# The values' products of two groups of heads in one PSUM bank's rows

## What was changed

Two groups of four heads (a pair) now share the rows of PV. Each head slot of the value tile is 48 columns wide: the values of the even group's head at column 0, those of the odd group's at column 32, each followed by a column of ones, zeros between. The even group's weights are columns 0 to 31, the odd group's 16 to 47, so its values fall into rows 16 to 24 of the same 32 rows; the accumulation runs over eight steps. PV is copied out, transposed and divided twice a batch instead of four times, a round on 32 sums and 256 products per partition instead of 16 and 128. The columns of wq and wk are permuted on loading to keep the order of the heads. In the lists, "ot" stands after steps 0 and 8, "xt" and "kp" come one step later and "v" one step earlier, and the statistics move.

```diff
+PAIR = 2
+PAIRS = H // (HG * PAIR)
+SHARE = 32 // PAIR
+def values_of(tile, t, g, j):
+    return tile[:, t, g // PAIR, j, SHARE * (g % PAIR):SHARE * (g % PAIR) + 32]
+def store_values(tile):
+    return tile[:].rearrange("p t a j (s c) -> p (t a j) s c", c=SHARE)[:, :, 0::2, 0:DH]
+def values_in(bank):
+    return bank[:].rearrange("p t (a s e) -> p (t a) s e", s=PAIR, e=DH)
 class Early:
...
         self.kt, self.qt = (sb(n, [P, T, P], F32R) for n in ("kt", "qt"))
-        self.va = sb("va", [P, T, H, 32])
+        self.va = sb("va", [P, T, PAIRS, HG, 32 + SHARE])
         self.norm = (sb("st", [P, T, 6]), sb("mv", [P, T, 2]), sb("ve", [P, T]), sb("rs", [P, T, 1]))
...
             own.settle()
-            own.step(nc.gpsimd.memset(early.va[:, :, :, DH:DH + 1], 1.0))
+            for k in range(PAIR):
+                own.step(nc.gpsimd.memset(early.va[:, :, :, :, 32 * k + DH:32 * k + DH + 1], 1.0))
             own.settle()
...
                     act.wait_ge(first_v.sem, 1)
-                    nc.scalar.activation(early.va[:, :, :, 0:DH], Z[:].rearrange("p t (h e) -> p t h e", h=H),
-                                         ACT.Copy)
+                    nc.scalar.activation(store_values(early.va), values_in(Z), ACT.Copy)
...
 SMALL = [
-    [("ot", -1, 3)], [("xt", 1, 0)], [("kp", 1, 0)], [],
-    [("qp", 1, 0)], [("nm", 0, 2)], [("ot", 0, 0)], [("v", 1, 0)],
-    [("ft", -1, 0), ("ot", 0, 1)], [("g", -1, 0)], [("g", -1, 1)], [("g", -1, 2)],
-    [("g", -1, 3), ("ot", 0, 2)], [("y", -1, 0)], [("y", -1, 1)], [("y", -1, 2), ("y", -1, 3)]]
+    [("ot", -1, 1)], [], [("xt", 1, 0)], [("kp", 1, 0)],
+    [("qp", 1, 0)], [("nm", 0, 2)], [("v", 1, 0)], [],
+    [("ft", -1, 0), ("ot", 0, 0)], [("g", -1, 0)], [("g", -1, 1)], [("g", -1, 2)],
+    [("g", -1, 3)], [("y", -1, 0)], [("y", -1, 1)], [("y", -1, 2), ("y", -1, 3)]]
 FOR_ACT = ("v",)
-STATS_NEXT = {7: (0, 1), 9: (2, 3), 11: ()}
-STATS_LAST = {3: (0, 1), 5: (2, 3), 6: ()}
+STATS_NEXT = {6: (0, 1), 7: (2, 3), 14: ()}
+STATS_LAST = {4: (0, 1), 5: (2, 3), 6: ()}
 LAST_MLP = ("ft", "g", "y")
...
         nr = [sb(f"nr{k}", [32, P], F32R) for k in range(2)]
-        va = [early.va, sb("va1", [P, T, H, 32])]
+        va = [early.va, sb("va1", [P, T, PAIRS, HG, 32 + SHARE])]
         pr = [sb(f"pr{k}", [P, HG, N]) for k in range(2)]
         oTs = [sb(f"oTs{k}", [P, T, P]) for k in range(2)]
-        rden = sb("rden", [P, T, HG, 1])
+        rden = sb("rden", [P, T, PAIR * HG, 1])
         osum = sb("osum", [P, T, D])
...
         pv_mm = sig("pv_mm", STEPS)
-        pv_out = sig("pv_out", GRP)
-        per = {"st": UNITS, "mx": UNITS, "kp": 1, "qp": 1, "ot": GRP, "nm": GRP, "ft": 1, "g": FT, "y": T, "xt": 1,
+        pv_out = sig("pv_out", PAIRS)
+        per = {"st": UNITS, "mx": UNITS, "kp": 1, "qp": 1, "ot": PAIRS, "nm": GRP, "ft": 1, "g": FT, "y": T, "xt": 1,
                "v": 1}
...
-                    pool.wait_ge(used["ot"].sem, prv.at(used["ot"], GRP))
+                    pool.wait_ge(used["ot"].sem, prv.at(used["ot"], PAIRS))
                     nc.gpsimd.tensor_tensor(xf[:], osum[:], xx[prv.parity][:], ALU.add).then_inc(xf_ready.sem, 1)
...
             own.settle()
-            own.step(nc.gpsimd.memset(va[1][:, :, :, DH:DH + 1], 1.0))
+            for k in range(PAIR):
+                own.step(nc.gpsimd.memset(va[1][:, :, :, :, 32 * k + DH:32 * k + DH + 1], 1.0))
             own.settle()
...
                 elif name == "v":
-                    nc.scalar.activation(va[p][:, :, :, 0:DH], m[:].rearrange("p t (h e) -> p t h e", h=H),
-                                         ACT.Copy).then_inc(used["v"].sem, 1)
+                    nc.scalar.activation(store_values(va[p]), values_in(m), ACT.Copy).then_inc(used["v"].sem, 1)
                 elif name == "g":
...
                 nc.scalar.activation(pr[k % 2][:, j], bank[:].rearrange("p a b -> p (a b)"),
                                      ACT.Exp, scale=SM_SCALE).then_inc(used["st"].sem, 1)
-            def weights_out(B, g):
+            def weights_out(B, n):
                 if B.exists:
-                    act.wait_ge(pv_mm.sem, B.at(pv_mm, T * (g + 1)))
-                    nc.scalar.activation(oTs[g % 2][:], PV[:], ACT.Copy).then_inc(pv_out.sem, 1)
+                    act.wait_ge(pv_mm.sem, B.at(pv_mm, PAIR * T * (n + 1)))
+                    nc.scalar.activation(oTs[n % 2][:], PV[:], ACT.Copy).then_inc(pv_out.sem, 1)
             def batch_steps(B):
                 for k in range(STEPS):
                     for j in range(HG):
                         exponential(B, k, j)
                         if j == 1 and k == 0:
-                            weights_out(B + -1, GRP - 1)
-                        elif j == 1 and k % T == 0:
-                            weights_out(B, k // T - 1)
+                            weights_out(B + -1, PAIRS - 1)
+                        elif j == 1 and k % (PAIR * T) == 0:
+                            weights_out(B, k // (PAIR * T) - 1)
                         if j == 1:
                             for name, rel, n in MID.get(k, []):
                                 small(B, rel, name, n)
...
                     if n == 0 and not C.first:
                         dve.wait_ge(xf_ready.sem, C.at(xf_ready, 0))
-                    o = m[:].rearrange("p t (j r) -> p t j r", j=HG)
+                    o = m[:].rearrange("p t (j r) -> p t j r", r=SHARE)
                     own.step(nc.vector.reciprocal(rden[:], o[:, :, :, DH:DH + 1]))
                     own.settle()
                     nc.vector.tensor_tensor(
-                        osum[:, :, n * HG * DH:(n + 1) * HG * DH].rearrange("p t (j e) -> p t j e", j=HG),
-                        o[:, :, :, 0:DH], rden[:].broadcast_to([P, T, HG, DH]), ALU.mult).then_inc(used["ot"].sem, 1)
+                        osum[:, :, n * (D // PAIRS):(n + 1) * (D // PAIRS)].rearrange("p t (j e) -> p t j e", e=DH),
+                        o[:, :, :, 0:DH], rden[:].broadcast_to([P, T, PAIR * HG, DH]),
+                        ALU.mult).then_inc(used["ot"].sem, 1)
                 elif name == "y":
                     dve.wait_ge(made["y"].sem, C.at(made["y"], n + 1))
                     dve.wait_ge(xfb_ready.sem, C.at(xfb_ready, 1))
...
                     return
                 g, kt = k // T, k % T
                 pe.wait_ge(used["st"].sem, B.at(used["st"], HG * (k + 1)))
-                if kt == 0:
+                if k % (PAIR * T) == 0:
                     if g == 0 and not B.first:
                         pe.wait_ge(used["v"].sem, B.at(used["v"], 1))
                     if g > 0 or not B.first:
-                        pe.wait_ge(pv_out.sem, B.at(pv_out, g))
+                        pe.wait_ge(pv_out.sem, B.at(pv_out, g // PAIR))
                 for j in range(HG):
-                    mm = pe.matmul(flat(PV)[rows_of(j)], va[B.parity][:, kt, g * HG + j], pr[k % 2][:, j],
-                                   start=(kt == 0), stop=(kt == T - 1), skip_group_check=True)
+                    mm = pe.matmul(flat(PV)[rows_of(j)], values_of(va[B.parity], kt, g, j), pr[k % 2][:, j],
+                                   start=(k % (PAIR * T) == 0), stop=((k + 1) % (PAIR * T) == 0),
+                                   skip_group_check=True)
                 mm.then_inc(pv_mm.sem, 1)
             def batch_steps(B):
...
+    def by_group(w):
+        return np.asarray(w).reshape(D, PAIRS, HG, PAIR, DH).transpose(0, 1, 3, 2, 4).reshape(D, D)
     f = np.float32
...
         "wv": inputs["L1_attn_wv"],
-        "wq1": inputs["L1_attn_wq"], "wk": inputs["L1_attn_wk"],
+        "wq1": by_group(inputs["L1_attn_wq"]), "wk": by_group(inputs["L1_attn_wk"]),
         "theta_t": rows(theta), "c_pos_t": np.broadcast_to(pos[:, :, None], (P, T, P)),
```

## What the kernel has to compute

```python
x = x + 0.5 * _L1_ffn_ref(_layernorm(x, axis=-1), ...)
x = x + _L1_attn_ref(_layernorm(x, axis=-1), ...)
x = x + 0.5 * _L1_ffn_ref(_layernorm(x, axis=-1), ...)

def _L1_attn_ref(x, ln_scale, ln_bias, wq, wk, wv):        # x [16, 512, 128]
    h, hd = 16, 8
    xn = _layernorm(x, ln_scale, ln_bias)
    q, k, v = (xn @ w).reshape(bs, sl, h, hd).transpose(0, 2, 1, 3)   # for wq, wk, wv
    scores = jnp.einsum('bhid,bhjd->bhij', q, k)
    probs = jax.nn.softmax(scores / jnp.sqrt(128.0), axis=-1)
    out = jnp.einsum('bhij,bhjd->bhid', probs, v)
    return out.transpose(0, 2, 1, 3).reshape(bs, sl, -1) + xn

def _L1_ffn_ref(x, w1, b1, w2, b2):                         # width 512
    h = jax.nn.relu(jnp.einsum('bsd,dw->bsw', x, w1) + b1)
    return jnp.einsum('bsw,wd->bsd', h, w2) + b2
```

## The kernel as it stood

| | |
|---|---|
| time, median of 3 runs | 1980.31 us (1979.03 to 1980.67) |
| the profiled execution | 1978.75 us, span 1976.9 us |
| busy over the span: TensorE, VectorE, ScalarE, GpSimd | 96%, 78%, 60%, 34% |
| granted TensorE clock, whole span | 0.99 |
| exponentials, ScalarE, 128x512 | 1024, mean 609 ns |
| strips fetched for keys / queries, issue to landing, median | 3.1 / 3.4 us |

### Its profile

The page is one execution under the profiler, slowest core; times in us unless marked ns, Lnnn a source line. Parts: engine busy times, 40 slices in busy tenths (PEclk is TensorE's granted clock), DMA queues, the critical chain, the costliest instruction groups (busy, mean ns, idle before and its releaser), DMA issues. The chain is left out here.

```text
span 1976.9 us, 34600 instructions
## 1 busy us (share of the span) xinstructions
PE 1889.2 (96%) x12468; PEld 1308.3 (66%) x12468; DVE 1542.2 (78%) x3888; ACT 1179.2 (60%) x2210; POOL 670.7 (34%) x766
## 2 busy tenths in 40 slices
PE   2999999999999999999999979999999999999997
PEld 2888888888888888888888834444444444444443
DVE  5777776677767766776677679999999999999991
ACT  3344444444444444444444438888888888888884
POOL 2433433343234323432343223333333333333311
PEclk9999999999999999999999969999999999999998
DMA  3000000000000000000010032222222222223210
GB/s 132 7 11 1 12 11 12 1 12 12 12 1 11 12 12 1 12 12 11 1 38 7 6 102 87 87 87 89 91 91 89 90 88 87 87 88 90 87 40 11
DMA packets 49994, 85.83 MB, mean 43 GB/s; under 512 B 6753, under 2 KB 11105, under 8 KB 49761
## 3 DMA queue, kind: packets, MB, share of 16 engines
q1 hardware_dynamic: 47920, 81.85, 13.3%
q10 hardware_dynamic: 1904, 1.78, 0.3%
HBM read 49.26 MB, written 34.87 MB: 43 GB/s over the span
## 5 line engine op out<-in xcount | busy, mean ns | idle before, releaser
L1507 DVE TENSOR_REDUCE b_nm<-b_MX 128x1 f32<-128x512 f32 x1024 | 651.4, 682 | 45.1 <-PE b_MX L1615 27.1
L1400 ACT ACTIVATE b_pr<-b_ST 128x512 f32<-128x512 f32 x1024 | 552.3, 609 | 91.8 <-PE b_ST L1603 89.7
L517 ACT ACTIVATE s<-G 128x512 f32<-128x512 f32 x306 | 182.6, 597 | 293.7 <-PE G L836 289.5
L671 DVE TENSOR_TENSOR su<-U,s 128x512 f32<-128x512 f32 x272 | 187.0, 687 | 208.1 <-PE U L836 105.6
L841 PE MATMUL Y<-w_wd,h 128*128 128x128 f32 x2448 | 327.4, 277 | 4.3 <-DVE h L680 4.3
L841 PEld LDWEIGHTS Y<-w_wd,h 128*128 128x128 f32 x2448 | 308.1, 191 | 26.8 <-DVE h L680 14.7
L1615 PE MATMUL b_MX<-b_kt,b_qt 32*128 32x512 f32 x768 | 236.7, 504 | 2.4 <-DVE b_nm L1507 2.4
L1603 PE MATMUL b_ST<-b_qt,b_kt 32*128 32x512 f32 x768 | 214.7, 494 | 2.7 <-ACT b_pr L1400 1.5
L1603 PEld LDWEIGHTS b_ST<-b_qt,b_kt 32*128 32x128 f32 x768 | 83.1, 181 | 195.1 <-ACT b_pr L1400 140.3
L680 DVE TENSOR_TENSOR h<-C,su 128x512 f32<-128x512 f32 x272 | 188.0, 691 | 9.3
L834 PE MATMUL G<-xh,w_wgh 128*128 128x512 f32 x306 | 145.2, 475 | 0.0
(11 more groups left out here) (295 smaller groups left out, 3697.5 us busy)
## 6 DMA issues: line engine op xcount, KB each, us to landing
b_kt<-staging SPq DMA_DIRECT2D x48, 256.0 KB, 3.1
b_qt<-staging SPq DMA_DIRECT2D x48, 256.0 KB, 3.4
staging<-e_khi SPq DMA_DIRECT2D x32, 256.0 KB, 2.9
staging<-e_qhi SPq DMA_DIRECT2D x32, 256.0 KB, 2.9
xin<-in_x SPq DMA_DIRECT2D x17, 256.0 KB, 2.8
mid<-xo SPq DMA_DIRECT2D x16, 256.0 KB, 2.0
staging<-e_klo SPq DMA_DIRECT2D x16, 256.0 KB, 2.9
staging<-e_qlo SPq DMA_DIRECT2D x16, 256.0 KB, 2.9
```

Source lines behind the costliest of these rows:

```text
L517: nc.scalar.activation(sbuf_s[n % 2][:], G[n % 2][:], ACT.Silu).then_inc(act_done.sem, 1)
L671: nc.vector.tensor_tensor(out[:], U[:], sbuf_s[n % 2][:], ALU.mult).then_inc(up_used.sem, 1)
L1400: nc.scalar.activation(pr[k % 2][:, j], bank[:].rearrange("p a b -> p (a b)"), ACT.Exp, scale=SM_SCALE).then_inc(used["st"].sem, 1)
L1507: nc.vector.tensor_reduce(nm[g % 2][:, c:c + 1], bank[:].rearrange("p a b -> p (a b)"), AX.X, ALU.max).then_inc(used["mx"].sem, 1)
```

## On the chip

About level: a run takes 0.43% less time than it did.

The changed kernel takes 1971.57 us, the median of six runs (1969.92 to 1972.60); six runs of the kernel before on the same chips have a median of 1980.49 us. The ratio is 0.9957 with a 95% interval of 0.9944 to 0.9970, so the change takes off about 8.9 us.

What follows compares the result with a forecast made beforehand. The prediction took VectorE to set the back's mean pace, with ScalarE able to set it in single steps. Savings of 16 x 0.8 to 0.9 us, about 13 us, with the front unchanged, gave 1967 us, between 1960 and 1974.

Steps and rivals of the forecast that it cites:

- VectorE sets the mean pace, so the time falls by what VectorE sheds: In the back, VectorE, busy 559 of 600 us, mostly with maxima, was said to set the mean pace.
- A reciprocal of 32 elements costs 16 ns more than one of 16, and VectorE sheds 0.8 us a batch: VectorE's reciprocal and product: four rounds of 540 ns become two of about 687 ns, 0.8 us less a batch.
- The crowded steps 4 and 12 may add something: Steps 4 and 12, where ScalarE also copied the products, were to add 0.1 to 0.3 us of gain a batch.
- TensorE reads fuller, but its ends are modelled and it waits for banks: In the back, TensorE's fuller busy reading was discounted, leaving VectorE to set the mean pace; no size given.
- All engines shed at least 0.8 us, so no other takes the gain away: Per batch VectorE loses 0.8 us, ScalarE 1.2 us, TensorE 1.25 us, so no other engine takes the gain away.
- The chain of the keys may slide by a step and stall the next batch: Keys' projection one step later: a full slide loses 1.7 us a batch, ending near 1994 us; slower had chance 0.05.

## Afterwards

### Why the number held and its reason did not

The main cause of the gain is a place in a ring of PSUM banks: a small piece of work that no longer takes its turn there. The back keeps four banks for scores whose row maxima VectorE takes, and everything small that TensorE makes (projections, transposes, the MLP) takes its turn in the same ring. Before the change, two small pieces stood between the last pair of scores of step 12 and the first of step 13: a product of the MLP and the transposes of a group's products. With four banks, the later pair then lands on exactly the two banks of the earlier pair, and its last matmul has to wait for the second of their maxima. With one piece between them, it needs only the bank of the first of those maxima, which is done 0.6 us sooner. From the earlier pair to the products of step 13 took 2.34 us before and 1.77 us after: 0.57 us in each of 15 batches. Steps 0 to 8 became 0.06 us longer, which leaves 0.51 us a batch, 7.7 us in 15 batches, beside 7.9 us between the two profiled executions and 8.9 us between the medians. With the places alone given back to the changed kernel, and no work, it took 1979.97 us, a ratio of 1.0006 (0.9996 to 1.0015) to the kernel before, and the 2.34 us were back.

The place is needed for the gain, but it isn't enough alone, since other work ends just behind it. With the place gone and two ScalarE copies a batch put back, in steps 4 and 12, the kernel took 1977.86 us, a ratio of 0.9993 (0.9984 to 1.0002): the stretch behind step 12 took 1.95 instead of 1.77 us, and steps 0 to 8 took 0.26 us more. And in the timeline before the change the four transposes keep TensorE from the next scores until 1454.28 us, only 0.15 us before the last of them starts; an estimate from these starts is that without the place, but with the transposes, no more than these 0.15 of the 0.57 us would come. No run tried that. So the gain is that of a whole piece removed: its turn in the ring was the last wait, its work on two engines the next ones.

Point by point:

- *VectorE sets the mean pace, so the time falls by what VectorE sheds.* This step failed. With two of the four reciprocals left out of the kernel before, 0.56 us of VectorE's queue a batch and more than the whole change took from it, the time stayed (1979.08 against 1979.31 us). A share of 93% and little idle time before the maxima did not mean that the path ran through all of VectorE's work; behind step 12 it ran through two maxima, by the banks that they free.
- *A reciprocal of 32 elements costs 16 ns more than one of 16, and VectorE sheds 0.8 us a batch.* The term was mis-sized: the reciprocal took 348 ns instead of 249, 100 ns more for 16 elements, while the product grew as forecast, from 291 to 425 ns. A round holds VectorE's queue for 0.72 us instead of 0.49, so four rounds to two shed 4 x 0.49 - 2 x 0.72 = 0.52 us. That this is just about the 0.51 us by which a batch became shorter is a coincidence, and a tempting one: the run with fewer reciprocals was needed to see it. The Trainium skill, VectorE: DVE Perf Modes, section First, the fixed hardware budget, says that reciprocal runs on iterative divide operations with a repeat count of 8. The trace agrees with it as far as the price goes: 6.2 ns for an element against about 1.0 ns for the product. That the repeats are the reason is not shown.
- *The crowded steps 4 and 12 may add something.* Step 12 was rightly named, but for ScalarE's copy in it and not for the bank. In the kernel before, neither the copy of step 12 left out (1978.46 us), nor three of its four transposes (1978.81 us), nor both (1978.50 us) gained anything, since the bank was the last to come. In the changed kernel, where the next scores no longer wait for that bank, two more ScalarE copies a batch cost 6.3 us. In step 4 nothing was gained: steps 0 to 8 took 26.39 us before and 26.45 us after, and the time that TensorE no longer worked there it waited.
- *TensorE reads fuller, but its ends are modelled and it waits for banks.* It was set aside too lightly. By the distances from the start of one piece to the next it worked in steps 9 to 15 nearly without a gap (0.8 us of waits in 22.45 us, 0.14 us of them behind the transposes), so that was the part in which a freed bank could count in full; in steps 0 to 8, with about 3.1 us of waits, the work taken out turned into waits.
- *All engines shed at least 0.8 us, so no other takes the gain away.* It failed with the first. VectorE shed 0.52 us, and TensorE 1.06 us and not 1.25: four transposes held it for 0.53 us by their starts, which is less than their lengths add up to. And shed work is worth what its own step's last wait is worth. ScalarE and TensorE lost work in steps 4 and 6 as well and none of it came through. Which engine holds steps 0 to 8 was not settled by the runs.
- *The chain of the keys may slide by a step and stall the next batch.* It did not. With the old order of the small work restored, the time was 1969.81 us and a batch 0.05 us shorter, so the new order is worth about nothing either way.

The forecast of 1967 us missed by 4.6 us and lies inside its range, and that is luck: it was added up from VectorE's work, which was worth nothing where it alone was taken out, and the bank that made the gain stands in no term of it. The Trainium skill, Perfetto Trace Analysis, section Optimization Strategy, says that a gap which repeats for a stretch on the engine that should be saturated can mean that there isn't enough SBUF or PSUM for the next tile. By that the trace agrees: the wait behind step 12 came in every batch, and it was for a bank of PSUM.

### What to carry to other kernels

Where short-lived results share a ring of buffers, count a piece of work by its place in the ring before its length: one more piece between two pairs of the main loop moves the wait from the older to the newer consumer. To test it, add an empty turn of the ring without any work; if the time moves, the place is a cost of its own, and no shortening of the piece will help while it stands. With the place gone, what the piece costs its engines counts again. And cut the period of a steady loop by its steps in both traces first: a gain that sits in one step of sixteen is not that of an average load.

### What the runs showed of the hardware

A reciprocal of 32 elements per partition out of PSUM took 347 ns and one of 16 elements 247 ns, 6.2 ns per element, where the product took about 1.0 ns per element. Behind a maximum, a 242 ns reciprocal of 16 elements from SBUF delayed the next maximum by only 0.16 to 0.19 us. The two maxima of a pair, each shown with about 0.68 us, start 0.61 us apart. Four transposes of 128x128, each shown with 273 ns, held TensorE for 0.53 us together, and the eight matmuls that the profile shows for a step's products, each with about 605 ns, for 1.00 us: what a matmul costs its engine is the distance to the next start, not its own length.
